# Low halves of the own-adapter row blocks: from VectorE to GpSimd, over rows that ScalarE scales in place

## What was changed

ACT first multiplies the gathered rows by `SW` in place, in fp32, in front of the splits of `x1`; the high half is then a plain copy of the scaled row, and GpSimd subtracts it from the scaled row. The three groups of low halves leave DVE's first pair. One semaphore counts both of ACT's passes.

```diff
 # GpSimd, after the gathers and before norms_of(1)
+            for g in range(HC):
+                pl.wait_ge(sem["bg_scaled_hi"], HC + g + 1)
+                G.tensor_tensor(BG[:, 1, g, :], bgs[:, g], BG[:, 0, g, :], ALU.subtract).then_inc(sem["bg_lo"], 1)
 # ACT
+            def adapter_rows_scaled():
+                act.wait_ge(sem["bg_gathered"], 16 * HC)
+                for g in range(HC):
+                    A(bgs[:, g], bgs[:, g], Cp, scale=SW).then_inc(sem["bg_scaled_hi"], 1)
             def adapter_rows_hi():
-                act.wait_ge(sem["bg_gathered"], 16 * HC)
                 act.wait_ge(sem["kd_written"], 32)
                 act.wait_ge(sem["k_rest_written"], 16)
+                act.wait_ge(sem["bg_scaled_hi"], HC)
                 for g in range(HC):
-                    A(BG[:, 0, g, :], bgs[:, g], Cp, scale=SW).then_inc(sem["bg_hi"], 1)
+                    A(BG[:, 0, g, :], bgs[:, g], Cp).then_inc(sem["bg_scaled_hi"], 1)
 ...
             row_scales(0)
+            adapter_rows_scaled()
             for o in range(KD):
                 x1_hi(0, o)
 # DVE, pair(c, cn)
                 if opening:
-                    w_lo(2), adapter_rows_lo(0, 3)
+                    w_lo(2)
 ...
                 gates(c)
-                if opening:
-                    adapter_rows_lo(3, 5)
 ...
                 x2(c)
                 if opening:
-                    adapter_rows_lo(5, HC), w_lo(4)
+                    w_lo(4)
-            def adapter_rows_lo(g0, g1):
-                for g in range(g0, g1):
-                    v.wait_ge(sem["bg_hi"], g + 1)
-                    STT(BG[:, 1, g, :], bgs[:, g], SW, BG[:, 0, g, :], Mu, Su).then_inc(sem["bg_lo"], 1)
```

More of the change, by code:

```diff
@@ L214, in build @@
             "m1_ps m1_hi m1_lo bw_ps bw_hi bw_lo lb_scaled w3_ps w3_sum w3_hi w3_lo "
-            "bg_hi bg_lo w_hi w_lo idx_ready bg_gathered cond_gathered "
+            "bg_scaled_hi bg_lo w_hi w_lo idx_ready bg_gathered cond_gathered "
             "y_ready y_masked var_ready eps_added rstd_ready rs1_ready t1_ready clip1 q1_tr q1_drained "
```

## The program it belongs to

```python
def _L2_cond_ref(x, adapter_mapping, W, b, lora_As, lora_Bs):
    base_out = jnp.einsum('bti,oi->bto', x, W) + b
    A = lora_As[adapter_mapping]
    Bm = lora_Bs[adapter_mapping]            # the rows in question: (64, 16, 512)
    lora_h = jnp.einsum('bti,bir->btr', x, A)
    lora_out = jnp.einsum('btr,bro->bto', lora_h, Bm)
    return base_out + lora_out * SCALING
```

## Baseline

| what | value |
|---|---|
| time, median of 3 (range) | 453.08 us (452.77 to 455.25) |
| the profiled execution, its own time | 455.86 us |
| its span in the trace | 454.0 us |
| granted TensorE clock, mean | 0.966 |
| granted TensorE clock, 136 to 139 us, 141 to 143 us, 145 to 147 us | 1.00, 0.50, 1.00 |
| busy: PE, DVE, ACT, POOL | 410.5 (90%), 337.3 (74%), 181.0 (40%), 84.8 us (19%) |
| the 8 low halves on DVE (L1077) | 680 to 686 ns each, from 105.5 to 126.8 us |
| the 8 high halves on ACT (L487) | 612 to 613 ns each, from 103.1 to 106.8 us |

### Profiler output for the unedited kernel

The page is one execution under the profiler, slowest core; times in us unless marked ns, Lnnn a source line. Parts: engine busy times, 40 slices in busy tenths (PEclk is TensorE's granted clock), DMA queues, the critical chain, the costliest instruction groups (busy, mean ns, idle before and its releaser), DMA issues.

```text
span 454.0 us, 7901 instructions
## 1 busy us (share of the span) xinstructions
PE 410.5 (90%) x3080; PEld 218.5 (48%) x3080; DVE 337.3 (74%) x761; ACT 181.0 (40%) x289; POOL 84.8 (19%) x92
## 2 busy tenths in 40 slices
PE   0469959789997999999999999999999999999995
PEld 0336523346455554545555454645544555344441
DVE  7895496787899967779885959987697944456564
ACT  3756525647226553121665312276231153221111
POOL 0000148100320310012040001125730000033433
PEclk9986976999998999999999999999999999999998
DMA  7966814281101114120012420111330000087762
GB/s 238 421 214 239 239 65 121 64 287 58 56 1 25 25 35 151 47 95 13 15 24 53 155 80 35 24 23 27 82 124 0 1 3 0 2 162 175 150 162 92
DMA packets 48813, 42.94 MB, mean 95 GB/s; under 512 B 32752, under 2 KB 34832, under 8 KB 48144
## 3 DMA queue, kind: packets, MB, share of 16 engines
q1 hardware_dynamic: 47632, 40.18, 30.1%
q0 software_dynamic: 1152, 2.36, 2.0%
HBM read 30.92 MB, written 4.28 MB: 78 GB/s over the span
## 4 chain that ended last, share of the span: by engine, by line
PE 67%; DVE 22%; ACT 5%; issue 4%; DMA 0%; POOLq 0%; POOL 0%; DVEq 0%
PE out L1168 34%; PE row L1168 8%; PE row L1276 7%; PE misc L1168 6%; PE row L1161 4%; PE out L1161 3%; DVE mid L867 2%; DVE mid L868 2%; DVE small L818 1%; ACT mid L515 1%; PE turned L1168 1%; DVE mid L978 1%; DVE row_tiles L826 1%; DVE row_tiles L825 1%; PE out L1183 1%
## 5 line engine op out<-in xcount | busy, mean ns | idle before, releaser
L1168 PE MATMUL out<-mid,M 128*128 128x512 f16 x192 | 44.3, 379 | 1.8 <-DVE mid L887 1.6
L1168 PE MATMUL row<-row_tiles,X 128*128 128x512 f16 x192 | 44.4, 379 | 1.1 <-DVE X L983 1.1
L496 ACT ACTIVATE row_tiles<-row_tiles,cst,small 128x512 f32<-128x512 f32 x32 | 25.9, 809 | 46.1 <-DVE small L820 45.7
L364 POOL TENSOR_TENSOR small<-small,cst 128x1 f32<-128x1 f32 x16 | 7.3, 454 | 193.1 <-DVE small L815 193.1
L1168 PE MATMUL out<-Wqk,mid 128*128 128x512 f16 x192 | 42.9, 379 | 0.4 <-DVE mid L951 0.2
L1168 PE MATMUL out<-mid,Wc 128*128 128x512 f16 x192 | 42.8, 379 | 0.0
L1168 PE MATMUL out<-mid,Wf 128*128 128x512 f16 x192 | 42.7, 379 | 0.0
L400 POOL TENSOR_TENSOR mid<-mid,gamma_row 128x512 f32<-128x512 f32 x16 | 20.3, 1270 | 95.7 <-DVE mid L1147 95.7
L1276 PE MATMUL row<-toeplitz,x_in_chunk 128*64 128x512 f32 (+3 forms) x256 | 37.3, 445 | 0.0
L372 POOL TENSOR_TENSOR row_tiles<-row_tiles,b_row 128x512 f32<-128x512 f32 x16 | 21.0, 1318 | 68.7 <-DVE row_tiles L857 68.6
L1168 PEld LDWEIGHTS row<-row_tiles,X 128*128 128x128 f16 x192 | 18.5, 98 | 24.7 <-DVE X L983 2.1
(11 more groups left out here) (257 smaller groups left out, 771.3 us busy)
## 6 DMA issues: line engine op xcount, KB each, us to landing
toeplitz<-s_kernels SPq DMA_DIRECT2D x16, 512.0 KB, 4.0
x_in_chunk<-xT SPq DMA_DIRECT2D x16, 256.0 KB, 3.5
out<-mid SPq DMA_DIRECT2D x16, 256.0 KB, 2.6
X<-w SPq DMA_DIRECT2D x2, 1024.0 KB, 9.6
mid<-masks_p SPq DMA_DIRECT2D x2, 1024.0 KB, 13.1
mid<-masks_n SPq DMA_DIRECT2D x2, 1024.0 KB, 15.5
Wf<-AsN SPq DMA_DIRECT2D x1, 1024.0 KB, 7.7
X<-Wc SPq DMA_DIRECT2D x1, 1024.0 KB, 8.0
```

Source lines behind the costliest of these rows:

```text
L496: A(YM[:, j, :], YM[:, j, :], Id, bias=magic, scale=scale[:, j:j + 1]).then_inc(done, 1)
L1168: last = P.matmul(o, lhsT(a), rhs(b), start=start and n == 0, stop=stop and n == NP)
```

## Measured

Change in run time: +0.56%.

| | before | after |
|---|---|---|
| time, median (range) of 11 launches each | 453.08 us (452.0 to 455.7) | 456.17 us (454.99 to 458.67) |
| ratio, with its 95% interval | | 1.0056 (1.0029 to 1.0084) |
| the profiled execution, and its span | 455.86, 454.0 us | 456.32, 454.5 us |
| busy: PE, DVE, ACT, POOL | 410.5, 337.3, 181.0, 84.8 us | 408.9, 336.7, 185.2, 96.5 us |

The change makes the kernel about 0.6% slower: 3.1 us by the medians. The two profiled executions hide it, as their spans differ by 0.5 us. The reason is the setup, which the change doesn't touch. Here is one stretch of both traces, before and then after; the columns are the stretch, its length, PE's busy time (and instructions), the granted clock, the DMA share and GB/s.

A forecast was written before the change was run, and what follows sets the result against it. TensorE was taken to set the first pair's pace, except where it waits for DVE. Terms +1.5 (start), +3 (gates), -1.8 (wait) and -1.4 (clock), about +1.4 us, gave 454.5 us, within 451.0 to 457.6 in 8 of 10 cases.

The forecast's parts named there:

- Fewer instructions on DVE take 1.8 us off the wait ahead of the adapter matmuls: First pair, TensorE's 2.95 us wait for DVE: removing the low halves from DVE shortens it by about 1.8 us.
- ACT's eight scalings delay TensorE's start by 1.5 us: Head of the first pair: eight scalings (4.25 us) start TensorE some 1.5 us later, after a pause of about 3.1 us.
- The gates' small operations each wait for a subtraction, and 3 us of it reach TensorE: DVE's gate chain beside GpSimd's subtractions: it ends 4 to 5 us later, some 3 reaching TensorE beyond the late start.
- The clock gives 1.4 us back, as the wait ahead of the adapter matmuls shrinks: Adapter matmuls, partly at a clock of 0.50 after idling: 4.39 us against 2.96; with less waiting, 1.4 us return.
- The longer pause at the head may lose as much by the clock: Head of the first pair: TensorE's longer pause may lose as much as the 1.4 us the clock returns.
- If GpSimd doesn't disturb the gates, about 451.5 us: Case for the whole kernel: GpSimd's subtractions leave DVE's gate chain undisturbed, and the time is about 451.5 us.

## Review

### Why the prediction's range held, and which two of its terms were off

The main cause of the slowdown is that GpSimd's eight subtractions ran beside the short dependent instructions of DVE's gates, the chain that picks and weighs two experts for each token. The gate chain took 8.28 us in place of 4.05, and TensorE waited 3.27 us for it. Taking the subtractions alone out of the changed kernel brought the gates back to 4.06 us and the time from 456.17 to 453.46 us; keeping them, but starting them after the gates, gave 4.05 us and 453.9 us. With the subtractions kept and ACT's scalings removed, the kernel stayed at 456.21 us. In the traces, from a common mark at the end of the setup to the last matmul, the subtractions cost 3.80 us in the kernels without the scalings and 2.08 us in those with them. ACT's scalings are the smaller part of this slowdown: 1.31 us beside the subtractions. Alone they cost 3.03 us, as in that trace the clock also fell at the head of the pair (1.69 us).

The forecast was 454.5 us (451.0 to 457.6), most likely within 0.5% of before; measured were 456.17 us, 0.6% above, an outcome that had been given 0.36. The range was wide enough for two terms that were off by 0.8 and 1.05 us in the same direction. Point by point:

- *Fewer instructions on DVE take 1.8 us off the wait ahead of the adapter matmuls.* Held. With the removal from DVE alone, that wait fell from 2.95 to 1.15 us and the kernel took 450.93 us against 452.89.
- *ACT's eight scalings delay TensorE's start by 1.5 us.* Held: 4.25 us for eight, a start 1.32 us later, a pause of 2.95 us.
- *The gates' small operations each wait for a subtraction, and 3 us of it reach TensorE.* The mechanism held: five waits in a row made the chain 4.23 us longer, and 4.67 - 1.32 = 3.35 us of that reached TensorE's next group, the turn of the gated ranks. But the clock behind this new wait was put at nothing. After 3.27 us of idling the turn ran at a granted clock of 0.50 and took 1.12 us in place of 0.66, and DVE's next instruction, which needs its result by way of ACT, came another 0.45 us later. DVE has no gap from there to the adapter matmuls, where it sets the pace, so that there the subtractions cost 3.80 us. This term was 0.8 us too small.
- *The clock gives 1.4 us back, as the wait ahead of the adapter matmuls shrinks.* This step failed. The adapter matmuls did run in 2.97 us in place of 4.39, but they started 3.33 us later than before and the kernel ended 2.98 us later: 0.35 us came back and not 1.4. TensorE caught up with DVE and ACT again within the pair, and waited in small pieces that it didn't have before: 0.39 us for DVE's scaled rows, 0.18 us for a transposing DMA behind DVE's clipped rows, and a slower `Wqk` group (8.25 us, before 7.93) behind the low halves of c. It was no matter of the late DVE: in the four kernels that leave out the subtractions, the scalings or both, or start the subtractions after the gates, the adapter matmuls, at 2.97 us in each, began between 1.80 us earlier and 2.01 us later than before, and 0.32 to 0.35 us came back in every one.
- *The longer pause at the head may lose as much by the clock.* It didn't in the profiled launch (7.93 us for the first 36 matmuls, as before), but it did in the kernel without the subtractions, behind the same pause (9.62 us). What decides between the two is not shown; that the profiled launch was spared is luck for the forecast.
- *If GpSimd doesn't disturb the gates, about 451.5 us.* Too low. The closest run, with the subtractions held back, took 453.9 us, and its trace, from the mark, was level with the kernel before (0.11 us earlier). That figure counts 1.4 us from the clock, of which 0.35 came back, and nothing for DVE instructions behind the gates, which lost 0.7 us.

The prediction's own terms, 1.5, 3, -1.8 and -1.4, add up to 1.3 us, where it says about 1.4. As measured they are 1.32 for the start, 3.80 for the gates, -1.80 for DVE's shorter list and -0.35 for the clock, together +2.97 us; the traces differ by 2.98 and the medians by 3.09 us.

That GpSimd's and DVE's instructions wait for each other whole is seen in both directions here: the first subtraction took 2743 ns behind a DVE instruction that ended at 104.35 us, and four of DVE's took 1.11 to 1.20 us in place of 0.16 to 0.19. The Trainium skill, page "SBUF — State Buffer", section "Who interferes with whom", describes one lock for a port pair of SBUF, the on-chip working memory, that DVE and GpSimd share: a DVE instruction in a two-port mode contends for it, or one with two SBUF inputs while GpSimd reads SBUF, and whoever comes second waits for the whole of the other's instruction. The traces agree: the two-input gates stretched (1.11 and 1.19 us), as did two low halves of x2 beside subtractions started after the gates (0.98 and 1.04 us in place of 0.69), while FIND_INDEX8 (0.16 us) and the instructions with an operand in PSUM (0.68 us) kept their time. Two of the stretched gates, a cast and an add of a constant, have one tensor in SBUF; in which mode they ran no run shows.

### What to carry to other kernels

Before work is moved to GpSimd, look at which DVE instructions will run beside it, and not only at GpSimd's idle time: a chain of short dependent instructions can lose a whole GpSimd instruction at one link after another (five links and 4.2 us of waiting in a chain of 4.05 us here), while eight subtractions beside long instructions and such with a PSUM operand cost DVE 0.7 us. One added wait moves the work there. When a wait shrinks, count the gain of a recovered clock behind it only after asking which engine is waited for next: here 1.4 us were gained in the matmuls and 0.35 us were left at the end of the kernel. And ask of every new wait what it costs in clock: the one for the gates was followed by 0.50.

### What the runs showed of the hardware

- A small cast and a small add of a constant with one tensor in SBUF, 128x8 and 128x4 fp32, waited for GpSimd as the two-operand instructions did (1.20 and 1.16 us in place of 0.17 and 0.16). Size was no protection.
- A clock recovered in one stretch need not shorten the kernel by as much: the adapter matmuls took 2.97 us in place of 4.39 in the changed kernel and in all four variants of it, and in each only 0.32 to 0.35 us of it were left at the last matmul.
- Pauses of TensorE of equal length had different sequels: behind 2.95 us the clock fell in the kernel before (the adapter matmuls, 4.39 us for 2.97) and in the kernel without subtractions (9.62 us for 7.93), and didn't at the head of the changed kernel and of the one with the subtractions held back (7.93 us). Behind 3.27 us it fell in both traces that have it (granted 0.50 in the first 1.2 us behind the pause; then nine matmuls, 3.12 and 3.19 us for 2.11).
